# Values copied into their strips by ScalarE, and three of four low halves of the scores by GpSimd, in a retention loop

**Profile.** One profiled execution on the slowest core, in us unless ns is written; L12 is line 12 of the kernel. 1 busy time (PEld: TensorE's weight loads), 2 busy tenths in 40 slices (PEclk: granted clock), 3 DMA queues, 4 the chain that ended last, 5 costly groups with the idle time before them and its releaser, 6 DMA issues.

```text
span 328.8 us, 6758 instructions
## 1 busy us (share of the span) xinstructions
PE 248.1 (75%) x2471; PEld 186.8 (57%) x2479; DVE 225.1 (68%) x644; ACT 137.6 (42%) x285; POOL 150.2 (46%) x196
## 2 busy tenths in 40 slices
PE   1996799798877899979999979867389999930000
PEld 0565779698867566745778976333366766620000
DVE  4876829899987689687687566777962653321983
ACT  3676673342442323515545532000016657540575
POOL 5997655888883364120011222000274677571330
PEclk9997599878995799997999976999759999995555
DMA  7888422130003900000002221600000000004303
GB/s 222 310 209 218 162 33 62 29 69 2 5 0 108 402 6 0 3 0 0 0 3 64 67 76 54 139 7 0 3 20 23 7 0 18 21 7 133 122 0 128
DMA packets 26817, 22.43 MB, mean 68 GB/s; under 512 B 11008, under 2 KB 23808, under 8 KB 26272
## 3 DMA queue, kind: packets, MB, share of 16 engines
q1 hardware_dynamic: 25504, 21.29, 21.4%
q0 software_dynamic: 1280, 0.71, 1.0%
HBM read 15.28 MB, written 8.78 MB: 73 GB/s over the span
## 4 chain that ended last, share of the span: by engine, by line
PE 33%; DVE 16%; ACT 3%; issue 3%; DMA 2%; POOL 1%; ACTq 0%; SPq 0%; POOLq 0%; DVEq 0%
PE ring L1089 5%; PE ring L1081 4%; PE ring L769 3%; PE ring L986 3%; PE ring L972 3%; PE ybank L1081 2%; DVE stats L1564 2%; ACT KD L1347 2%; PE ring L1035 1%; DVE P L1741 1%; PE ybank L986 1%; PE ybank L972 1%; DMA Hb<-ys_dram 1%; PE ring L1016 1%; POOL ys_dram L738 1%
## 5 line engine op out<-in xcount | busy, mean ns | idle before, releaser
L729 POOL DMA_INDIRECT VZB<-rows_dram,idx x20 | 20.4, 1022 | 45.0 <-DVE idx L1797 40.1
L854 PE MATMUL ybank<-PB,VZB 128*128 128x64 bf16 x768 | 35.6, 211 | 2.4 <-POOL PB L641 2.3
L854 PEld LDWEIGHTS ybank<-PB,VZB 128*128 128x128 bf16 x768 | 34.9, 113 | 3.7 <-POOL PB L641 2.9
L1244 ACT CAST PB<-P 128x512 bf16<-128x512 f32 x32 | 19.4, 618 | 25.8 <-DVE P L1515 25.7
L738 POOL DMA_INDIRECT ys_dram<-PB,SM x20 | 22.0, 1098 | 9.0 <-issue 4.6
L1515 DVE TENSOR_TENSOR P<-ring,M 128x512 f32<-128x512 f32 x32 | 20.5, 682 | 5.0 <-PE ring L819 5.0
L610 POOL COPY VZB<-Hb 64x128 bf16<-64x128 bf16 x64 | 21.8, 341 | 3.6
L641 POOL TENSOR_TENSOR PB<-P,PB 128x512 bf16<-128x512 f32 x16 | 19.7, 1229 | 8.2 <-ACT PB L1244 7.5
L1317 ACT ACTIVATE M<-ring,VC 128x320 f32<-128x320 f32 x11 | 5.8, 528 | 41.0 <-PE ring L1081 40.9
L710 POOL TENSOR_TENSOR GT<-QD,mv 128x512 f32<-128x512 f32 x3 | 3.1, 1042 | 35.6 <-DVE mv L1567 35.6
L1282 ACT ACTIVATE VZB<-VZB 128x512 f32<-128x512 f32 x16 | 10.1, 630 | 21.7 <-DVE VZB L1646 21.7
(11 more groups left out here) (285 smaller groups left out, 689.3 us busy)
## 6 DMA issues: line engine op xcount, KB each, us to landing
BIG<-ew_dram SPq DMA_DIRECT2D x2, 2048.0 KB, 10.2
QT<-qsplit_dram SPq DMA_DIRECT2D x8, 192.0 KB
W<-w_dram SPq DMA_DIRECT2D x1, 1124.0 KB, 8.7
X<-x_dram SPq DMA_DIRECT2D x4, 256.0 KB, 4.9
ys_dram<-X SPq DMA_DIRECT2D x1, 1024.0 KB, 3.9
qsplit_dram<-YN SPq DMA_DIRECT2D x4, 256.0 KB, 3.8
ksplit_dram<-YG SPq DMA_DIRECT2D x4, 256.0 KB, 3.1
V<-rows_dram SPq DMA_DIRECT2D x1, 1024.0 KB, 5.9
```

The lines of the kernel that those rows point to most:

```text
L729: nc.gpsimd.indirect_dma_start(out=XE[:, pair_slot(r, k), :], out_offset=None, in_=rows, in_offset=bass.IndirectOffsetOnAxis(ap=idx[:, r, ...
L854: last = nc.tensor.matmul(y, VS[:, u % 2, i, wv, r, :], PP[:, wp, HG * (u % 2) + g, at:at + CS], start=(c % TC == 0 and r == wv == wp == 0 ...
L1244: nc.scalar.copy(PP[:, 0, n % 8, :], P32[:, n % 3, :]).then_inc(sem("phi_ready"), 1)
```

**Timings so far.**

| What | us |
|---|---|
| median of 3 executions | 328.69 (327.09 to 329.38) |
| the profiled execution, its own time | 330.69 |
| its span in the trace | 328.8 |
| busy: TensorE matmuls / VectorE / GpSimd / ScalarE | 248.1 / 225.1 / 150.2 / 137.6 |
| retention loop in the trace | about 27.5 to 103 |

**Computes.**

```python
def step(S, qkv_t):
    q_t, k_t, v_t = qkv_t
    S = gamma[None, :, None, None] * S + k_t[..., :, None] * v_t[..., None, :]
    o_t = jnp.einsum('bhd,bhde->bhe', q_t, S)
    return (S, o_t)
# 4 batches of 512 tokens, 16 heads of 8 columns
```

**Change tried.** GpSimd keeps the strips of units 0 and 1, filled before the loop. For every later unit ScalarE fills them: the four copies of the high part at the end of the unit before, and the four copies of the low part between its casts of groups 0 and 1 of the unit itself. VectorE makes the low half of group 2 alone, after its fourth masking; GpSimd makes those of groups 0, 1 and 3.

```diff
+LOW_ON_DVE = 2
...
+        def lows_on_pool(n):
+            return (HG - 1) * (n // HG) + n % HG - (n % HG > LOW_ON_DVE)
         def low_made(eng, n):
-            eng.wait_ge(sem("plo_pool" if n % 2 else "plo_ready"), n // 2 + 1)
+            if n % HG == LOW_ON_DVE:
+                eng.wait_ge(sem("plo_ready"), n // HG + 1)
+            else:
+                eng.wait_ge(sem("plo_pool"), lows_on_pool(n) + 1)
...
             for u in range(NS):                                  # GpSimd
-                score_rest(HG * u + 1)
-                score_rest(HG * u + 3)
+                for g in range(HG):
+                    if g != LOW_ON_DVE:
+                        score_rest(HG * u + g)
                 for c in range(SC * u, SC * u + SC):
                     if c % TC < TC - 1:
                         mask_state(c)
-                if u >= 1 and u + 1 < NS:
-                    spread_v(u + 1)
...
+            def spread_v(u, part):                               # ScalarE
+                if part == 0:
+                    act.wait_ge(sem("vlo_ready"), u // SB + 1)
+                    act.wait_ge(sem("av_done"), SC * (u - 1))
+                    act.wait_ge(sem("vz_ready"), 8 * u)
+                for half in range(2):
+                    for head in range(2):
+                        src = VP[CS * half:CS * half + CS, part, 2 * u:2 * u + 2, :].rearrange(
+                            "p t (r a e) -> p t r a e", a=2, e=DH)[:, :, :, head, :]
+                        nc.scalar.copy(strips(u, half, part, head), src).then_inc(sem("vz_ready"), 1)
...
                     nc.scalar.copy(PP[:, 0, n % 8, :], P32[:, n % 3, :]).then_inc(sem("phi_ready"), 1)
+                    if g == 0 and u >= 2:
+                        spread_v(u, 1)
...
+                if 1 <= u < NS - 1:
+                    spread_v(u + 1, 0)
...
-                        if n % 2:                                # VectorE, after the masking of group n
+                        if g == HG - 1:
                             score_rest(n - 1)
```

More of the change, by code:

```diff
@@ L601, in spread_v @@
                 pool.wait_ge(sem("vlo_ready"), u // SB + 1)
-                if u >= 2:
-                    pool.wait_ge(sem("av_done"), SC * (u - 1))
-                    pool.wait_ge(sem("vz_ready"), 8 * (u - 1))
                 for part in range(2):
@@ L642, in score_rest @@
                                         ALU.subtract).then_inc(sem("plo_pool"), 1)
-                pool.wait_ge(sem("plo_pool"), n // 2 + 1)
+                pool.wait_ge(sem("plo_pool"), lows_on_pool(n) + 1)
             for u in range(NS):
-                score_rest(HG * u + 1)
-                score_rest(HG * u + 3)
+                for g in range(HG):
+                    if g != LOW_ON_DVE:
+                        score_rest(HG * u + g)
                 for c in range(SC * u, SC * u + SC):
```

**Forecast.** The loop was taken as bound by the chain mask, cast, low half, and by GpSimd's list of work. The terms summed to 1.5 - 1.2 - 1.8 = -1.5 us, giving 327.2 us, range 322 to 332.

**Effect.** Run time went up by 1.1%.

The changed kernel is slower: 332.88 us, median of 6 executions (332.24 to 334.29), against 329.03 us for the kernel before (6 executions, 327.09 to 331.25); the ratio is 1.0114, with a 95% interval of 1.0078 to 1.0149. The profiled execution took 334.29 us, with a span of 332.4 us (328.8 before).

The account below looks back on a forecast made before the run.

Parts of the forecast that it names:

- the term for the longer chain on VectorE: VectorE's maskings and subtractions in the loop: 4.45 us instead of 4.2, about 0.25 us a unit, 1.5 us over six units.
- The chain itself: VectorE's fourth masking in each unit from 2 on waits for GpSimd's first low half, 0.68 + 0.62 + 1.23 = 2.5 us.
- The steady unit: Each unit from 2 on: copies push the third cast to 3.7 us, so group 2's low half ends at 4.45 us.
- The rival: GpSimd's first low half queues behind the last state mask: 1 us in six units, about 334 us; slower by over 1%: 0.22.
- The gain in the last unit: In the loop's last unit, TensorE's wait of 1.20 us for a low half should go.
- The gain in the group norms: About two of the loop's three group norms lose a 0.9 us hold of a tiny VectorE operation; 1.8 us in all.
- The copies' price: Values' copies on ScalarE: at most 0.62 us each, estimated 0.3, or 1.2 us between the first two casts.

Follow-up runs that it names:

- both lists shortened: Against the changed kernel, GpSimd fills unit 2's strips and the MLP weights' low half is made after unit 5: 329.81 us, ratio 1.0010.

**Why the prediction was wrong.**

**The cause.** The kernel became 1.14% slower (ratio 1.0114, interval 1.0078 to 1.0149), and 3.3 of the 3.6 us between the two profiled spans arose in two of the eight units, 2 and 3, for two reasons.

In unit 2, which took 10.85 us instead of 8.76, four copies of values had been put on ScalarE ahead of its first cast, behind a table load, and four more behind that cast. VectorE's fourth masking, which needs the buffer that the first low half frees, waited 2.92 us. With the low halves put back where they were and the copies left on ScalarE, this unit still took 10.78 us, with VectorE's own subtraction waiting 2.22 us for the late cast. So its loss is that of the copies, whoever makes the low half. How it divides between the first four copies and the other four was not isolated: with all eight back on GpSimd the fourth masking's wait fell by 1.21 us, to 1.71, and the unit took 9.01 us.

In unit 3, which took 9.60 us instead of 8.39, the fourth masking waited 3.25 us for the first low half, which now stood on GpSimd behind a state mask that was late because unit 2 had been late, and behind the subtraction of the MLP weights. With the low halves put back this unit took 8.10 us, with the weights' subtraction moved away 8.35, and with unit 2's strips of values filled by GpSimd again 8.07.

That last edit alone, with nothing else undone, brought the kernel to 329.20 us, ratio 0.9997 (0.9963 to 1.0032); putting the low halves back alone brought it to 330.33 us, ratio 1.0033 (0.9994 to 1.0071). With VectorE keeping the low half of group 0 instead of group 2, so that the fourth masking waits for VectorE's own work, the kernel took 323.22 us, ratio 0.9825 (0.9750 to 0.9900), although all copies and all of GpSimd's subtractions stayed. Of the 11.2 us between this kernel's span and the changed kernel's, 4.1 us lie between the start of unit 2 and the end of the loop. The rest lies ahead of that and behind it, where TensorE's granted clock was higher (0.81 against 0.75 from 27 us to unit 2, 0.89 against 0.85 behind the loop); why it was is open.

**The step that failed** is the term for the longer chain on VectorE, from a unit's first masking to the end of its last subtraction, put at 4.45 us against 4.2: 0.25 us in each of six units, 1.5 us in all. It took one steady unit for all of them and missed the two units that differ. The stretch went from 4.89 to 7.12 us in unit 2, from 4.16 to 6.80 us in unit 3, and from 4.0 to 4.3 us to 4.98 or 4.99 us in units 4 to 7. Of the time to the end of the loop (VectorE's gating of the last batch's output), units 2 and 3 were to lose 0.5 us by the forecast's terms and lost 3.3; what follows was to win 2.0 us and won nothing (39.69 us before, 39.68 after).

- *The chain itself was seen.* The prediction said that the fourth masking would wait for GpSimd's first low half until 2.5 us after the unit's start, and it did: in unit 4 the masking started 2.68 us after the first one (67.90 to 70.58), having waited 0.79 us.
- *The steady unit was mis-sized.* Forecast at 4.45 us, it took 4.99 us in unit 4 (67.90 to 72.89). The difference is VectorE's subtraction, forecast at 0.73 us: it now runs beside GpSimd's and took 1.30.
- *Units 2 and 3 were not looked at one by one.* ScalarE's list ahead of unit 2 has four sigmoids and a table load; the copies behind them moved the first cast from 1.57 to 2.86 us after the unit's first masking. GpSimd's list ahead of unit 3 has the last state mask and the weights' subtraction.
- *The rival had the mechanism, in part.* It said that GpSimd's first low half would queue behind the last state mask, by 1 us in each of six units, for about 334 us (six more on the forecast of 327.2 are 333.2). The time came close to that, but by luck: the queue was costly in one unit alone, unit 3. In unit 2 GpSimd was idle and ScalarE was late.
- *The gain in the last unit did not come.* TensorE's wait of 1.20 us for a low half was to go; it was 1.12 us after. GpSimd no longer had copies ahead of the low halves, but one more low half to make, and later casts.
- *The gain in the group norms came, but not in the time.* The tiny VectorE operation that was held beside GpSimd's subtraction fell from 1.13 to 0.22 us in one batch, from 0.94 to 0.22 in another and from 0.44 to 0.22 in the third, 1.85 us together; 1.8 was forecast. From unit 4 to the gating the kernel was no faster for it: VectorE's stretch of maskings and subtraction was 0.7 to 1.0 us longer there in each of four units.
- *The copies' price was right.* 0.3 us each was estimated, and 295 ns was measured. The Trainium skill's page "ScalarE: Activation LUTs", section "What ACT_TABLE_LOAD costs", gives 186 ns plus 0.833 ns for each column for an ACTIVATE with immediate scale and bias, from which an estimate for 128 columns is 293 ns; the trace, which names these operations COPY, agrees.

**What to carry to other kernels.**

With a short ring of buffers, ask which engine frees the first buffer of a round. Here it paid to give the first release to the engine that waits for it, and the later ones to the engine that can be late: by that one choice VectorE's stretch of work in a steady unit (unit 4) was 3.27 us instead of 4.99. Before work is moved to an engine with idle time, read that engine's list around each iteration, since a mean over the loop hides the one iteration in which it stands behind something else. When a long wait is found, ask what the waited-for work was itself late for: in unit 2 the wait was for GpSimd, and the cause was on ScalarE. Of a moved operation's price, what counts is where it lies in the other engine's order.

**What the runs showed of the hardware.**

VectorE's subtraction of two SBUF operands took 0.69 us where GpSimd was idle (at 51.43 us in the kernel before). Beside GpSimd's subtractions it took 1.07 to 1.30 us in all eight units of the changed kernel. The masking, which has one operand in PSUM, stayed at 685 ns (682 before). With group 0's low half on VectorE the median was back at 692 ns, and one of the eight, which met the weights' subtraction on GpSimd, took 1853 ns. VectorE's subtraction ended 0.55 us after GpSimd's operation in unit 3 of the changed kernel (65.10 against 64.55 us), and 0.54 us after the weights' subtraction in that other kernel (58.06 against 57.52). The Trainium skill's page "SBUF — State Buffer", section "Who interferes with whom", says that a VectorE instruction with two SBUF inputs contends with a GpSimd instruction that reads SBUF, that the ports the two engines share are an exclusive lock, and that a VectorE instruction with at most one SBUF input, outside the two-port modes, does not contend. These rows agree with it.

TensorE's clock is part of this case, but its part is not isolated. From unit 2 to unit 4 the granted clock was 0.80 to 0.82 of full speed in the three kernels in which TensorE waited 2.29 us for a state in unit 2 (the changed kernel, the one with the copies alone moved, and the one with the weights' subtraction made later), and 0.96 in the kernel before. In the changed kernel 24 matmuls of 64 columns took 1.46 to 1.49 us between 58 and 75 us in the chunks at the lower of its two levels (1.2 GHz) and 0.86 us in those at the higher (2.4 GHz). A wait of that length did not always go with a lower clock: with both lists shortened TensorE waited 2.17 us at the end of unit 3, and the clock from unit 2 to unit 4 was 0.96. How much of the 3.3 us is the clock's stays open.
